# Half swaps of a rotary embedding moved from VectorE shuffles to DMAs within SBUF

**Trace summary.** The page is one execution under the profiler, slowest core; times in us unless marked ns, Lnnn a source line. Parts: engine busy times, 40 slices in busy tenths (PEclk is TensorE's granted clock), DMA queues, the critical chain, the costliest instruction groups (busy, mean ns, idle before and its releaser), DMA issues.

```text
span 607.5 us, 21001 instructions; the slowest of 8 cores (596.1 to 607.5 us)
## 1 busy us (share of the span) xinstructions
PE 445.2 (73%) x8865; PEld 340.9 (56%) x8865; DVE 417.4 (69%) x1156; ACT 258.4 (43%) x765; POOL 276.9 (46%) x186
## 2 busy tenths in 40 slices
PE   0804788878787786887877677877878689796874
PEld 0501224666665575765665566766756578575753
DVE  6523972768858859767679667488675875848743
ACT  1310257554274264263455254532645425453442
POOL 9341102657437547347257155373353732527420
PEclk9966589798899899798899798887989875979786
DMA  8354002300300110300110201103011000000000
GB/s 184 96 68 122 1 2 50 128 3 3 107 2 4 37 37 3 106 3 2 38 37 18 91 4 37 37 2 106 3 37 36 2 2 3 3 2 3 2 3 10
DMA packets 19991, 21.73 MB, mean 36 GB/s; under 512 B 1444, under 2 KB 18515, under 8 KB 19827
## 3 DMA queue, kind: packets, MB, share of 16 engines
q1 hardware_dynamic: 19659, 20.01, 12.2%
q0 software_dynamic: 240, 0.39, 0.5%
HBM read 18.67 MB, written 0.52 MB: 32 GB/s over the span
## 4 chain that ended last, share of the span: by engine, by line
issue 35%; DVE 20%; PE 19%; POOL 19%; DMA 5%; ACT 2%; SPq 1%; POOLq 0%; DVEq 0%; ACTq 0%
PE PS L343 18%; POOL temps L1151 8%; DMA kst<-oT 4%; POOL oT L1179 4%; POOL qr L1160 3%; POOL kr L1160 2%; DVE qr L869 2%; POOL weights L1170 2%; DVE temps L878 2%; DVE mx L1101 2%; DVE rstd L806 1%; DVE temps L907 1%; DVE rd_row L929 1%; DVE kr L869 1%; DVE temps L917 1%
## 5 line engine op out<-in xcount | busy, mean ns | idle before, releaser
L1151 POOL TENSOR_TENSOR temps<-temps,rot_sb 128x768 f32<-128x768 f32 (+5 forms) x48 | 95.8, 2005 | 94.3 <-ACT temps L693 94.2
L716 ACT ACTIVATE temps<-temps,low 128x64 f32<-128x64 f32 x256 | 85.6, 339 | 64.5 <-DVE low L910 64.5
L343 PE MATMUL PS<-V,temps 32*32 32x64 f32 x4064 | 80.5, 236 | 7.5 <-DVE temps L917 6.4
L343 PE MATMUL PS<-xa,slab 128*128 128x192 f32 (+5 forms) x384 | 73.0, 341 | 14.7 <-DVE xa L944 6.1
L343 PEld LDWEIGHTS PS<-V,temps 32*32 32x32 f32 x4064 | 70.6, 119 | 21.5 <-issue 18.7
L343 PEld LDWEIGHTS PS<-xa,slab 128*128 128x128 f32 x384 | 62.2, 198 | 22.9 <-issue 14.9
L693 ACT ACTIVATE temps<-PS,par_all 128x768 f32<-128x768 f32 (+5 forms) x48 | 41.9, 874 | 77.0 <-PE PS L343 46.6
L1160 POOL TENSOR_TENSOR kr<-kr,temps 128x768 f32<-128x768 f32 (+5 forms) x24 | 41.9, 1745 | 56.7 <-DVE kr L869 37.1
L1179 POOL TENSOR_TENSOR oT<-oT,rd_row 128x384 f32<-128x384 f32 (+4 forms) x48 | 47.5, 995 | 42.7 <-DVE oT L937 42.7
L1170 POOL TENSOR_TENSOR weights<-rk_row,rn 128x768 f32<-128x768 f32 (+4 forms) x24 | 31.9, 1330 | 75.3 <-DVE rk_row L896 75.3
L738 ACT ACTIVATE hid<-PS,hbias 128x192 f32<-128x192 f32 (+9 forms) x36 | 14.5, 401 | 110.1 <-PE PS L343 110.0
(11 more groups left out here) (127 smaller groups left out, 803.5 us busy)
## 6 DMA issues: line engine op xcount, KB each, us to landing
slab<-qkv SPq DMA_DIRECT2D x6, 1536.0 KB, 9.6
wo_sb<-wo SPq DMA_DIRECT2D x6, 512.0 KB, 4.1
w_sb<-w SPq DMA_DIRECT2D x6, 341.0 KB
rot_sb<-rot SPq DMA_DIRECT2D x1, 896.0 KB, 13.4
kst<-oT SPq DMA_DIRECT2D x6, 128.0 KB
w_sb<-w SPq DMA_DIRECT2D x6, 128.0 KB
slab<-scr_q SPq DMA_DIRECT2D x1, 648.0 KB
kst<-oT POOLq DMA_DIRECT2D x3, 128.0 KB, 7.2
```

The lines of the kernel that those rows point to most:

```text
L343: return pe.matmul(o, l, r, start=start, stop=stop, **k)
L716: n = act.activation(seg, seg, ACT.Exp, bias=low[:, par, p, w:w + 1], scale=-1.0, accum_out=psums[:, par, p, w:w + 1])
L1151: pool.tensor_tensor((uq, uk)[t][:, :, 0:n], (qE, kE)[t][:, :, 0:n], rot_sb[:, 2 * t + 1:2 * t + 2, W * ka:W * e].broadcast_to([128, GP, n ...
```

**Starting point.**

| what | us |
|---|---|
| time, median of 3 executions (609.67 to 611.38) | 610.18 |
| the profiled execution's own time | 610.92 |
| its span, slowest core (2) | 607.5 |
| spans of the eight cores | 596.1 to 607.5 |
| mean granted clock of the cores | 0.872 to 0.890 |
| busy: TensorE | 445.2 (73%) |
| busy: VectorE | 417.4 (69%) |
| busy: GpSimd | 276.9 (46%) |
| busy: ScalarE | 258.4 (43%) |

**Task.**

```python
def rotate_half(x):
    x1, x2 = jnp.split(x, 2, -1)
    return jnp.concatenate([-x2, x1], -1)

def attn_layer(x, Wqkv, qs, ksc, Wo):
    q, k, v = jnp.split(x @ Wqkv, 3, -1)          # then split into heads
    q, k = l2norm(q) * qs, l2norm(k) * ksc
    q = q * cos * scale + rotate_half(q) * sin * scale
    k = k * cos * inv + rotate_half(k) * sin * inv
    return local_attention(q, k, v) @ Wo

for i in range(6):
    x = attn_layer(shift_tokens(x), ...) + x
    x = ffn_layer(shift_tokens(x), ...) + x
```

**Modification.** VectorE's shuffles go. SyncE now copies qE and kE into uq and uk with the halves exchanged, in eight transfers of 16 partitions for each of q and k of an item, and GpSimd's sine product follows that copy and works in place on uq and uk. The sine tables are loaded with their halves exchanged to match. The weights of layers 1 to 5 are issued by ScalarE, at points of its own order of steps, and no longer by SyncE.

```diff
-    DVE=("T0 T1 w0 cq w1 hq y hk ck d t0 d d d d d n d d s n d d s t1 d u d n n d n d9 d d d n n nm s n n n n T0+ n d n",
-         "T1 d G0 G1 G2 w0 z w1 cq hq t0 hk n t1 n s n ck n n s n n s n n n n n n",
-         "T0 T1 w0 cq w1 hq y hk ck d t0 d d d d d n d s n d s t1 n d u d d n n d d s d9 d d d n n n n n n nm n T0+ d n",
-         "T1 G0 G1 G2 d w0 w1 z cq hq t0 hk s n t1 n n n ck n n n s n n n n s n n"),
+    DVE=("T0 T1 w0 cq w1 y ck d t0 d d d d d n d d s n d d s t1 d u d n n d n d9 d d d n n nm s n n n n T0+ n d n",
+         "T1 d G0 G1 G2 w0 z w1 cq t0 n t1 n s n ck n n s n n s n n n n n n",
+         "T0 T1 w0 cq w1 y ck d t0 d d d d d n d s n d s t1 n d u d d n n d d s d9 d d d n n n n n n nm n T0+ d n",
+         "T1 G0 G1 G2 d w0 w1 z cq t0 s n t1 n n n ck n n n s n n n n s n n"),
...
-            def weights(layer):
-                k = layer % 2
-                if layer >= 2:
-
-                    sp.wait_ge(v_mm, items_upto(2 * layer - 3))
-                if layer >= 1:
-                    projections(layer)
-                if layer >= 2:
-                    sp.wait_ge(y_mm, 2 * layer - 2)
-                sp.dma_start(wo_sb[:, k], wo[PAIRS * layer:PAIRS * layer + PAIRS].rearrange("k p c -> p k c")).then_inc(ld_wo[k], 16)
-                if layer >= 2:
-                    sp.wait_ge(z_mm, 2 * layer - 2)
-                sp.dma_start(w1_sb[:, k], w1[layer]).then_inc(ld_w[k], 16)
-                sp.dma_start(w2_sb[:, k, 0:HT, :], w2[layer, 0:HT * 128].rearrange("(j p) n -> p j n", p=128)).then_inc(ld_w[k], 16)
-                sp.dma_start(w2_sb[0:TAIL, k, HT, :], w2[layer, HT * 128:HID]).then_inc(ld_w[k], 16)
+            def swapped(i, t):
+
+                _, _, _, ka, _, e = place(i)
+                n = (e - ka) * W
+                sp.wait_ge((q_ev, k_ev)[t], i + 1)
+                need(sp, r_ok[t], i)
+                for r in range(0, 128, 16):
+                    sp.dma_start((uq, uk)[t][r:r + 16, :, 0:n], (qE, kE)[t][r ^ 16:(r ^ 16) + 16, :, 0:n]).then_inc(sw_ok[t], 16)
 
             projections(0)
-            sp.dma_start(rot_sb[:], rot.rearrange("p (a t) -> p a t", a=4)).then_inc(ld_rot, 16)
+            rot4 = rot.rearrange("p (a t) -> p a t", a=4)
+            sp.dma_start(rot_sb[:, 0:4:2], rot4[:, 0:4:2]).then_inc(ld_rot, 16)
+            for r in range(0, 128, 16):
+                sp.dma_start(rot_sb[r:r + 16, 1:4:2], rot4[r ^ 16:(r ^ 16) + 16, 1:4:2]).then_inc(ld_rot, 16)
...
-            weights(0)
+            sp.dma_start(wo_sb[:, 0], wo[0:PAIRS].rearrange("k p c -> p k c")).then_inc(ld_wo[0], 16)
+            for t in range(2):
+                swapped(0, t)
+            sp.dma_start(w1_sb[:, 0], w1[0]).then_inc(ld_w[0], 16)
+            sp.dma_start(w2_sb[:, 0, 0:HT, :], w2[0, 0:HT * 128].rearrange("(j p) n -> p j n", p=128)).then_inc(ld_w[0], 16)
+            sp.dma_start(w2_sb[0:TAIL, 0, HT, :], w2[0, HT * 128:HID]).then_inc(ld_w[0], 16)
...
-            sp.wait_ge(a_sT, 32)
-            for layer in range(1, DEPTH):
-                weights(layer)
+            for i in range(1, ITEMS):
+                for t in range(2):
+                    swapped(i, t)
...
-                need(act, u_ok[t], i)
+                need(act, sw_ok[t], 128 * i)
...
+            def load_projections(layer):
+                k = layer % 2
+                act.dma_start(slab[:, k], qkv[PAIRS * layer:PAIRS * layer + PAIRS].rearrange("k p a c -> p k a c")).then_inc(ld_qkv[k], 16)
+
+            def load_out(layer):
+                k = layer % 2
+                need(act, y_mm, 2 * layer - 2)
+                act.dma_start(wo_sb[:, k], wo[PAIRS * layer:PAIRS * layer + PAIRS].rearrange("k p c -> p k c")).then_inc(ld_wo[k], 16)
+
+            def load_ffn(layer):
+                k = layer % 2
+                need(act, z_mm, 2 * layer - 2)
+                act.dma_start(w1_sb[:, k], w1[layer]).then_inc(ld_w[k], 16)
+                act.dma_start(w2_sb[:, k, 0:HT, :], w2[layer, 0:HT * 128].rearrange("(j p) n -> p j n", p=128)).then_inc(ld_w[k], 16)
+                act.dma_start(w2_sb[0:TAIL, k, HT, :], w2[layer, HT * 128:HID]).then_inc(ld_w[k], 16)
+
             def value(i):
-                _, g, _, ka, _, e = place(i)
+                part, g, _, ka, _, e = place(i)
                 act.wait_ge(v_mm, i + 1)
                 need(act, o_mm, 2 * i - 2)
                 copy(V[g][:, ka:e, :], bQ[:, 0:128 * (e - ka)].rearrange("p (w c) -> p w c", c=128)).then_inc(v_ev, 1)
+                if g and part % 2 and part + 3 < PARTS:
+                    load_projections((part + 3) // 2)
...
+                if part % 2 and part + 3 < PARTS:
+                    load_out((part + 3) // 2)
...
+                if j == 0 and part and part % 2 == 0 and part + 2 < PARTS:
+                    load_ffn((part + 2) // 2)
...
+            act.wait_ge(a_sT, 32)
+            load_projections(1)
+            load_out(1)
+            load_ffn(1)
...
-            SWAP = [(i + 16) % 32 for i in range(32)]
-
-            def swap(i, t):
-                _, _, _, ka, _, e = place(i)
-                a = (uq, uk)[t][:, :, 0:(e - ka) * W]
-                v.wait_ge(u_ok[t], i + 1)
-                v.stream_shuffle(a, a, SWAP).then_inc(sh_ok[t], 1)
...
-                pool.wait_ge((q_ev, k_ev)[t], i + 1)
-                need(pool, r_ok[t], i)
-                pool.tensor_tensor((uq, uk)[t][:, :, 0:n], (qE, kE)[t][:, :, 0:n],
+                pool.wait_ge(sw_ok[t], 128 * i + 128)
+                pool.tensor_tensor((uq, uk)[t][:, :, 0:n], (uq, uk)[t][:, :, 0:n],
...
-                pool.wait_ge(sh_ok[t], i + 1)
+                pool.wait_ge(u_ok[t], i + 1)
```

More of the change, by code:

```diff
@@ L205, in gated_stack_kernel @@
         q_mm, k_mm, v_mm, q_ev, k_ev, v_ev = (sem(n) for n in ("q_mm", "k_mm", "v_mm", "q_ev", "k_ev", "v_ev"))
-        sq_ok, cos_ok, u_ok, sh_ok, r_ok = (sems(n) for n in ("sq_ok", "cos_ok", "u_ok", "sh_ok", "r_ok"))
+        sq_ok, cos_ok, sw_ok, u_ok, r_ok = (sems(n) for n in ("sq_ok", "cos_ok", "sw_ok", "u_ok", "r_ok"))
         ss_mm, ss_tr, rs, rk_ok = (sem(n) for n in ("ss_mm", "ss_tr", "rs", "rk_ok"))
@@ L867, in cosine @@
                 need(v, s_mm, 2 * i - 2)
+                if (i, t) == (1, 1):
+                    v.wait_ge(a_on, 4)
                 dst = qr[par][:, :, 0:n] if t == 0 else kr[g][:, :, W * ka:W * e]
@@ L1030, in _ @@
             steps = dict(T0=(turned, -1, 0), T1=(turned, -1, 1), w0=(weigh, 0, 0), w1=(weigh, 0, 1),
-                         cq=(cosine, 1, 0), ck=(cosine, 1, 1), hq=(swap, 1, 0), hk=(swap, 1, 1),
+                         cq=(cosine, 1, 0), ck=(cosine, 1, 1),
                          t0=(turn, 0, 0), t1=(turn, 0, 1), n=(on(norms), 1), nn=(on(norms, 99), 0), n9=(on(norms, 99), 1),
@@ L1037, in _ @@
             v.wait_ge(ld_c, 32)
-            v.wait_ge(ld_rot, 16)
+            v.wait_ge(ld_rot, 144)
             def first_item():
-                swap(0, 0)
-                yield
                 cosine(0, 1)
-                yield
-                swap(0, 1)
                 yield
@@ L1091, in _ @@
             first = first_item()
-            run(first, 2)
+            run(first, 1)
             v.wait_ge(a_vmm, 1)
@@ L1183, in _ @@
                          jq=(join, 1, 0), jk=(join, 1, 1), W=(outer, 1), WW=(outer, 0))
-            pool.wait_ge(ld_rot, 16)
+            pool.wait_ge(ld_rot, 144)
             for t in range(2):
```

**After the run.** The edit cost 23.5% of the run time.

The kernel with the change takes 753.54 us (median, 750.31 to 757.67), the kernel before 609.92 us beside it: ratio 1.2346, 95% interval 1.2291 to 1.2402. The profiled execution took 757.67 us with a span of 755.5 us on the slowest core (6), the others 737.7 to 747.3; the cores' mean granted clock was 0.780 to 0.798, where it had been 0.872 to 0.890.

The account below looks back on a forecast made before the run. It took no engine as full in windowed attention, the items being held by handovers between VectorE, GpSimd and TensorE. Sum: 610.2 - 24 + 18, about 604 us, range 588 to 628.

Parts of the forecast that it names:

- The gain of 24 us for VectorE's relief: Windowed attention, six layers: half of the 47.8 us of VectorE's 48 shuffles becomes saved time, 24 us.
- The loss of 18 us for the transfers: Item opening each part: late q and k delay the weights' product about 1.5 us, 12 times, 18 us.
- its own bounds, 364 and 365.5 against 362.81: Profiled item: weights ready at 364 or 365.5 us behind a late k; their product could start only at 362.81.
- In the second item GpSimd is busy with other work and the transfer hides: Second item of each part: GpSimd's other work covers the transfer, so only the opening item loses time.
- the idea of slack: Profiled item: joins ended at 360.40, weights' product could start only at 362.81, so 2.4 us of delay are absorbed.
- a way to about 630 us: Eight issues serialise, meet weight loads: 24 items lose 2 us each, net of relief; slower by over 0.3%: chance 0.38.
- ScalarE's 25 weight issues cost perhaps 0.3 us each, mostly in idle time: Weight loads moved to ScalarE's queue: 25 issues, perhaps 0.3 us each, mostly in idle time.

**Why the prediction was wrong.**

It said 604 us, with a gain of 24 and a loss of 18; the kernel took 753.54 us against 609.92. **The main cause is the issuing of the swaps: SyncE needs 0.64 us from one small transfer to the next, sixteen stand in a row for each item, and the scores of each of 12 parts wait for the last of them.** TensorE waited 110.4 us for the joined k. With one transfer for each of q and k and the same bytes (the halves not exchanged) the kernel took 652.57 us; with eight transfers of 2 KB each, which the sine product only waited for, 743.2 us. So the count costs, and the bytes make up about 10 us.

The medians of the runs, put in order, split the whole difference. The steps add up to 142.5 us; the two kernels measured side by side differ by 143.6. The steps come from three sets of measurements; the kernel before took 609.9 to 611.0 us in each.

| step from the kernel before | us | difference |
|---|---|---|
| weights issued by ScalarE | 632.32 (before: 611.03) | +21.3 |
| shuffles taken out, halves not exchanged | 623.64 | -8.7 |
| one transfer each for q and k, halves not exchanged | 652.57 | +28.9 |
| four transfers each, halves not exchanged | 667.70 | +15.1 |
| eight transfers each, halves exchanged (the change) | 753.54 | +85.8 |

**The gain of 24 us for VectorE's relief: too large.** Taking half of the shuffles' 47.8 us was a guess about what lay on the path; the chain's own share of them, 12 us, was nearer. Without the shuffles, and without any exchange in their place, VectorE's busy time fell from 419.5 to 378.2 us, and the kernel's time by 8.7 us. Most of VectorE's work on the shuffles had not been what the parts waited for.

**The loss of 18 us for the transfers: this is the step that failed most.** It put q 3.5 to 5.6 us later and k 2.5 us behind, and called 2.4 us absorbed; its own bounds, 364 and 365.5 against 362.81, give 1.2 to 2.7 us a part, of which it took 1.5. It took the one issue in the trace, 0.37 us for 512 KB of weights, and left open that a smaller transfer would cost less. Measured: 0.59 us an issue within SBUF, for 2 KB, 48 KB or 384 KB alike, 0.64 us with the gap. In the item looked at q's sine product started 8.8 us after ScalarE's q and k's 4.7 us later, and the rotation took 18.0 us in place of 8.3. Of that about 9 us reached TensorE in each part (110.4 / 12), where 1.5 were forecast. The prediction also treated q's and k's issues as if only the transfer time separated them, though they share one queue.

**"In the second item GpSimd is busy with other work and the transfer hides": not from GpSimd.** Its sine product waited for a swap all 48 times, in both items of every part, 349.1 us in total, and the swaps also held ScalarE's next projections, 102.1 us. TensorE's own wait for k came once in each part, 12 times, as forecast.

**The loss is not even along the count.** From one transfer to four, each further issue for q and for k cost 5.0 us of the kernel's time, from four to eight 21.5 us each. An estimate from the pitch, 2 issues of 0.64 us in each of 12 parts, is 15.4 us. With four the join ended as TensorE became free for it (it waited 3.2 us in all), with eight it came too late; TensorE's busy time differs by only 4.3 us between the two (474.3 and 478.6), so the clock is not the reason. The prediction had the idea of slack, but set the delay against it too small. It also named a way to about 630 us: eight issues one behind the other at 0.4 us each that meet weight loads in the DMA engines. The first half of that came true, with 0.64 us each; the second wasn't needed, since transfers of 2 KB lose nearly as much.

**"ScalarE's 25 weight issues cost perhaps 0.3 us each, mostly in idle time": wrong in place, not in size.** An issue takes 0.35 to 0.46 us there, but in four parts three of them stand between the arrival of TensorE's product and the first Gelu, and push the Gelu's table load (1.28 us), which used to run during the wait, behind that arrival. With only the weights moved to ScalarE and the shuffles kept the kernel took 632.32 us, and with the three issues placed ahead of the wait 614.42 us. The order explains 2.57 us in each of the four parts; each had grown by 4.8 us on core 0, and the rest was not explained. The Trainium skill, page "ScalarE: Activation LUTs", section "What ACT_TABLE_LOAD costs", has 1283 ns for the load; the trace agrees, all 12 of the Gelu's took 1283 ns.

**What stays open: the 28.9 us of a single transfer.** There TensorE does not wait for the rotation at all. The traces offer a reason that was not tried apart: GpSimd's products now run later, beside VectorE's reciprocal roots. Some 6 us are in the opening attention, whose exponentials ran from 77.9 to 106.6 us, and without an exchange from 71.1 to 100.6. The first item's sine products started at 59.0 us in place of 28.4, as SyncE reached their swaps only at 53.4, and four small VectorE steps beside them and the joins took 1.2 to 2.2 us in place of 0.17 or 0.18; the row maxima that TensorE waited for stood behind them. In the layers the same is seen; the timeline of the kernel with one transfer each, 320 to 345 us:

```profile
337.15 2.24 POOL L1166 TENSOR_TENSOR temps<-temps,rot_sb 128x768 f32<-128x768 f32 x1 [0.84 <-DMA temps<-temps]
337.64 1.79 DVE L836 TENSOR_TENSOR root_t<-root_a,rn 128x24 f32<-128x24 f32 x1
339.35 1.81 POOL L1175 TENSOR_TENSOR qr<-qr,temps 128x768 f32<-128x768 f32 x1
339.47 1.73 DVE L839 SCALAR_TENSOR_TENSOR root_t<-root_t,rn 128x24 f32<-128x24 f32 x1
...
343.82 0.18 DVE L839 SCALAR_TENSOR_TENSOR root_t<-root_t,rn 128x24 f32<-128x24 f32 x1
```

A root step of 24 columns takes 0.18 us alone and 1.79 or 1.73 us beside a GpSimd product, and ends when that ends or a little after. Over the run the product of that step went from a mean of 180 ns without any exchange to 483 ns with one transfer (busy us, mean ns | idle before):

```profile
L832 DVE TENSOR_TENSOR root_t<-root_a,rn 128x24 f32<-128x24 f32 (+5 forms) x72 | 13.0, 180 | 2.0
...
L836 DVE TENSOR_TENSOR root_t<-root_a,rn 128x24 f32<-128x24 f32 (+5 forms) x72 | 34.8, 483 | 2.0
```

VectorE's busy time went from 378.2 to 403.6 us for the same 1060 instructions. Of its 216 root steps with two inputs, 11 started during a GpSimd product without an exchange and 35 with one transfer; none of the others took over 0.2 us. The lengthening is shown; that it makes up the loss is not. The Trainium skill, page "SBUF — State Buffer", section "Who interferes with whom", says that a VectorE instruction with two inputs in SBUF contends with a GpSimd instruction that reads SBUF, and the later one waits; the trace agrees for these steps.

The mean granted clock of the cores was 0.780 to 0.798 where it had been 0.872 to 0.890, and a score matmul took 278 ns where it had taken 229. TensorE's busy time for the same 8865 matmuls was 445.2 us before, 459.7 with the weights on ScalarE, 474.1 with one transfer, 474.3 with four and 478.6 with eight. So the clock may have a large share in the smaller steps and hardly any in the largest; the shares were not separated.

**What to carry to other kernels.**

Before a vector instruction is traded for transfers, count the issues, not the bytes: with a measured price for an issue of that kind, count times price plus the landing is the delay of the first consumer, and a second tensor on the same queue waits behind it. Set that delay against the slack of the engine that finally needs the data: here the issues inside it cost 5.0 us of the kernel's time each and those beyond it 21.5. Inside the slack is not free either, as work that is shifted can collide with other engines' (one transfer each lost 28.9 us with no wait of TensorE for it). A DMA issue moved to a compute engine goes ahead of that engine's waits, where its buffer is free by then, and not between a wait and the work it was for.

**What the runs showed of the hardware.**

- A transfer within SBUF took SyncE's queue a median of 586 to 597 ns to issue, whatever its size (2 KB, 48 KB, 384 KB), more than a 1536 KB load from HBM on that same queue, a median of 370 ns in the kernel before.
- Landing took a median of 1.8 us for 2 KB, 2.2 for 48 KB and 3.0 for 384 KB: 192 times the bytes, 1.2 us more.
- An issue on ScalarE between a wait and an activation also moves the table load of that activation behind it: the load, 1283 ns, then no longer hides in the wait.
- VectorE's root steps of 0.18 us took a median of 1.7 us, and up to 2.3, where they started during a GpSimd product. With one transfer 35 of 216 did, and 25.4 us of busy time were back on VectorE; with eight only 5 did, and VectorE was busy for only 362.5 us.
